# Image-by-image first normalisation in a mixture-of-experts and channel-attention kernel

**Profiler page.** The page is one execution under the profiler, slowest core; times in us unless marked ns, Lnnn a source line. Parts: engine busy times, 40 slices in busy tenths (PEclk is TensorE's granted clock), DMA queues, the critical chain, the costliest instruction groups (busy, mean ns, idle before and its releaser), DMA issues.

```text
span 110.9 us, 1753 instructions
## 1 busy us (share of the span) xinstructions
PE 102.5 (92%) x523; PEld 80.4 (72%) x524; DVE 79.7 (72%) x187; ACT 54.4 (49%) x117; POOL 55.2 (50%) x65
## 2 busy tenths in 40 slices
PE   5975997799999999999999999999989999999990
PEld 2234784657578888888888888899789779797780
DVE  0667568989737776686695782567998948999962
ACT  4037631238354266246337529464341847896620
POOL 2047979101514663584375467999722021539410
PEclk9999999999999999999999999999999999999999
DMA  3894053450000350440697000000000000000022
GB/s 90 248 312 164 0 157 126 89 204 0 0 0 0 80 204 3 102 182 0 206 422 318 0 6 0 0 0 0 3 0 0 0 6 3 0 0 0 0 95 95
DMA packets 3031, 8.64 MB, mean 78 GB/s; under 512 B 592, under 2 KB 1744, under 8 KB 2896
## 3 DMA queue, kind: packets, MB, share of 16 engines
q1 hardware_dynamic: 2736, 8.29, 21.8%
q10 hardware_dynamic: 288, 0.26, 0.7%
HBM read 8.03 MB, written 0.52 MB: 77 GB/s over the span
## 4 chain that ended last, share of the span: by engine, by line
PE 29%; DVE 27%; ACT 16%; issue 11%; POOL 7%; DMA 3%; SPq 2%; DVEq 1%; ACTq 1%; POOLq 0%
DVE h L951 15%; DVE ungated L942 7%; PE bank L685 6%; PE bank L609 6%; ACT w_hi L387 6%; PE bank L775 5%; ACT gelu L418 5%; POOL w_lo L276 4%; DMA w_raw<-w_moe 3%; PE bank L793 2%; PE bank L671 2%; ACT h_hi L387 2%; ACT wl_hi L387 2%; PE bank L816 2%; SPq L241 2%
## 5 line engine op out<-in xcount | busy, mean ns | idle before, releaser
L276 POOL TENSOR_TENSOR w_lo<-w_raw,w_hi 128x256 fp32r<-128x256 f32 (+1 forms) x33 | 34.9, 1067 | 32.8 <-ACT w_hi L387 32.2
L387 ACT ACTIVATE h_hi<-h 128x512 fp32r<-128x512 f32 (+1 forms) x18 | 10.5, 585 | 28.0 <-DVE h L951 28.0
L951 DVE TENSOR_TENSOR h<-ungated,gates 128x512 f32<-128x512 f32 (+1 forms) x18 | 19.6, 1096 | 1.5 <-DVE ungated L942 1.2
L609 PE MATMUL bank<-xn_hi,w_hi 128*128 128x512 f32 (+1 forms) x68 | 20.1, 376 | 0.0
L609 PE MATMUL bank<-xn_lo,w_hi 128*128 128x512 f32 (+1 forms) x68 | 19.6, 370 | 0.0
L609 PE MATMUL bank<-xn_hi,w_lo 128*128 128x512 f32 (+1 forms) x68 | 19.5, 368 | 0.0
L874 DVE TENSOR_TENSOR h_lo<-h,h_hi 128x512 fp32r<-128x512 f32 (+1 forms) x16 | 11.2, 697 | 10.6 <-ACT h_hi L387 10.5
L387 ACT ACTIVATE w_hi<-w_raw 128x512 fp32r<-128x512 f32 (+1 forms) x32 | 15.8, 512 | 0.3 <-DMA w_raw<-w_moe 0.3
L942 DVE TENSOR_TENSOR ungated<-gelu,bank 128x512 f32<-128x512 f32 (+1 forms) x18 | 11.3, 628 | 6.5 <-ACT gelu L418 5.9
L609 PEld LDWEIGHTS bank<-xn_hi,w_hi 128*128 128x128 f32 x68 | 12.0, 188 | 3.1 <-issue 1.1
L609 PEld LDWEIGHTS bank<-xn_hi,w_lo 128*128 128x128 f32 x68 | 12.2, 188 | 2.4
(11 more groups left out here) (129 smaller groups left out, 151.7 us busy)
## 6 DMA issues: line engine op xcount, KB each, us to landing
w_raw<-w_moe SPq DMA_DIRECT2D x7, 768.0 KB, 4.4
wl_raw<-w_attn SPq DMA_DIRECT2D x1, 1024.0 KB, 8.1
x_sb<-x SPq DMA_DIRECT2D x4, 128.0 KB, 2.2
w_raw<-w_moe SPq DMA_DIRECT2D x1, 512.0 KB, 4.3
w_raw<-w_moe SPq DMA_DIRECT2D x1, 256.0 KB, 3.2
out<-expo SPq DMA_DIRECT2D x2, 128.0 KB, 1.7
out<-expo ACTq DMA_DIRECT2D x2, 128.0 KB, 1.7
const_sb<-const SPq DMA_DIRECT2D x1, 151.0 KB, 2.9
```

The source lines that it names most:

```text
L276: nc.gpsimd.tensor_tensor(out_, whole, hi.bitcast(F32), ALU.subtract).then_inc(s, 1)
L387: copy = lambda out_, in_, **k: nc.scalar.activation(out_, in_, ACT.Copy, **k)
L609: last = mm(ps[:, cols], w, xx, start=(k == 0 and t == 0), stop=(k == 2 and t == CT - 1))
L951: tt_op(h[:, f, cols], ungated[:, s, f, cols], gates[:, bass.ds(e * T + cols.start, cols.stop - cols.start)], ALU.mult).then_inc(h_ready, 1)
```

**Old kernel.**

| What | Value |
|---|---|
| Device time, median of 3 runs | 112.91 us (112.72, 112.91, 114.16) |
| Span of the profiled execution (the profiled execution's own time) | 110.9 us |
| PE (TensorE) busy | 102.5 us, 92% |
| PE weight loads busy | 80.4 us, 72% |
| VectorE (DVE) busy | 79.7 us, 72% |
| ScalarE (ACT) busy | 54.4 us, 49% |
| GpSimd (POOL) busy | 55.2 us, 50% |
| PE busy from 24 to 80 us | 55.95 of 56.00 us |
| PE busy from 0 to 24 us | 19.75 us by the sum of its stretches |

**Task.**

```python
def _gn(v, G=32, eps=1e-05):        # groups of 8 channels, per image
    g = v.reshape(B_, G, C_ // G, H_, W_)
    m, s = mean(g), var(g)          # over channels of the group and positions
    return ((g - m) / sqrt(s + eps)).reshape(v.shape)

# block 0: mixture of 8 experts, 2 per token
logits = xn @ gate_w.T; probs = softmax(logits); top 2, renormalised -> combine
for e in range(8):
    h = gelu(xn @ w1[e].T) * (xn @ w3[e].T)
    out = out + combine[:, e:e + 1] * (h @ w2[e].T)
x = x + out
# block 1: channel attention over gn(x): 256 x 256 scores per image,
# the 9 largest of a row and the diagonal kept, softmax, times v, projection, bias
x = x + block1(_gn(x))
```

**Change tried.** The input comes in one load per image, on two queues (SyncE's and ScalarE's). The constants come in two loads, the matrix for the mean first. The first expert's w1 and w3 halves come in two loads. The statistics, means and variances of the first normalisation are taken for one image after the other. The second channel tile is centred by ScalarE. The low part of the first w3 is worked out by VectorE, not GpSimd. The first a/b unit runs all its passes on image 0, then on image 1, in 256 columns. The matmuls on zeros number 6 ahead, and 1, 1 and 2 between the steps; before there were 10, 2 and 4.

```diff
-WARM_EARLY, WARM_LATE = 10, 4
+WARM_EARLY, WARM_BETWEEN = 6, 2
...
-            return (0, B * CT) if rnd == 0 else (CT * (rnd - 1), CT * rnd)
+            return CT * (rnd % B), CT * (rnd % B + 1)
...
         def _(sp):
-            for q in range(B * CT):
-                b, t = q // CT, q % CT
-                sp.dma_start(x_sb[:, t, b, :], x_v[:, t, b, :]).then_inc(x_in[q], 16)
-            sp.dma_start(const_sb[:], const).then_inc(const_in, 16)
-
-            sp.dma_start(w_raw[:, 0, 0:WAB], w_moe[0:P, 0:WAB]).then_inc(w_first, 16)
+            sp.dma_start(x_sb[:, :, 0, :], x_v[:, :, 0, :]).then_inc(x_in[0], 16)
+            sp.dma_start(const_sb[:, 0:K_ID], const[:, 0:K_ID]).then_inc(mean_mat_in, 16)
+            for m in range(2):
+                half = slice(m * WAB // 2, (m + 1) * WAB // 2)
+                sp.dma_start(w_raw[:, 0, half], w_moe[0:P, half]).then_inc(w_first[m], 16)
...
+            sp.wait_ge(wb_lo, 1)
             load(2, 0)
...
         def _(pool):
...
-            pool.wait_ge(w_first, 16)
-            pool.wait_ge(wab_hi, 1)
-            w1, w3 = slice(0, WAB // 2), slice(WAB // 2, WAB)
+            inv_std(0)
+            w1 = slice(0, WAB // 2)
+            pool.wait_ge(w_first[0], 16)
+            pool.wait_ge(wa_hi, 1)
             low(w_lo[:, 0, w1], w_raw[:, 0, w1], w_hi[:, 0, w1], wa_lo)
-            for b in range(B):
-                inv_std(0, b)
-            low(w_lo[:, 0, w3], w_raw[:, 0, w3], w_hi[:, 0, w3], wab_lo)
+            inv_std(1)
...
-            y_lo(0, 0, 0)
             ab_lo(0, 0, 1)
-            y_lo(0, 0, 1)
+            y_lo(0, 0, 0)
             pool.wait_ge(w_in[1], loads_of(1, 1))
             ab_lo(1, 1, 0)
+            y_lo(0, 0, 1)
...
         def _(act):
+            act.dma_start(x_sb[:, :, 1, :], x_v[:, :, 1, :]).then_inc(x_in[1], 16)
+            act.dma_start(const_sb[:, K_ID:], const[:, K_ID:]).then_inc(const_in, 16)
...
+            centre(0, 0)
+            w1, w3 = slice(0, WAB // 2), slice(WAB // 2, WAB)
+            act.wait_ge(w_first[0], 16)
+            copy(w_hi[:, 0, w1], w_raw[:, 0, w1]).then_inc(wa_hi, 1)
+            norm_hi(0, 0)
+            act.wait_ge(w_first[1], 16)
+            copy(w_hi[:, 0, w3], w_raw[:, 0, w3]).then_inc(wab_hi, 1)
+            centre(1, 1)
+            act.wait_ge(gate_in, 16)
+            copy(gate_parts[:, :, 0, :], gate_sb[:].rearrange("p (t e) -> p t e", e=E)).then_inc(gate_hi_ready, 1)
+            norm_hi(1, 1)
             act.wait_ge(const_in, 16)
             copy(selector_r[:], selector).then_inc(selector_ready, 1)
             copy(neg_ident[:], ident, scale=-1.0).then_inc(negated, 1)
-            act.wait_ge(w_first, 16)
-            ab_hi(0, 0, 0, reused=False)
-            act.wait_ge(gate_in, 16)
-            copy(gate_parts[:, :, 0, :], gate_sb[:].rearrange("p (t e) -> p t e", e=E)).then_inc(gate_hi_ready, 1)
-            for b in range(B):
-                norm_hi(0, b)
...
             def first_ab():
...
                 for b in range(B):
-                    for m, ps in enumerate((a_ps[0], b_ps[0])):
+                    for m in range(2):
+                        pe.wait_ge((wa_hi, wab_hi)[m], 1)
                         for t in range(CT):
                             if m == 0:
                                 pe.wait_ge(xn_hi_ready[t], b + 1)
...
+                            part(b, m, 0, t)
+                    for m in range(2):
+                        pe.wait_ge((wa_lo, wb_lo)[m], 1)
                         for t in range(CT):
...
+                            part(b, m, 1, t)
+                    for t in range(CT):
+                        pe.wait_ge(xn_lo_ready, CT * b + t + 1)
+                        for m in range(2):
+                            last = part(b, m, 2, t)
...
             warm(WARM_EARLY)
-            pe.wait_ge(const_in, 16)
+            pe.wait_ge(mean_mat_in, 16)
             group_mean(0)
-            warm(2)
+            warm(1)
             group_var(0)
-            warm(WARM_LATE)
+            warm(1)
+            group_mean(1)
+            warm(WARM_BETWEEN)
+            group_var(1)
             first_ab()
...
         def _(dve):
...
-            for q in range(B * CT):
-                dve.wait_ge(x_in[q], 16)
-                nc.vector.bn_stats(stats[:, q, :], x_sb[:, q % CT, q // CT, :]).then_inc(stats_ready, 1)
-            for q in range(B * CT):
-                dve.wait_ge(stats_ready, q + 1)
-                channel_moments(q)
...
+            channel_stats(0, 0)
+            channel_stats(0, 1)
+            both_moments(0)
+            channel_stats(1, 0)
             norm_dev(0)
+            channel_stats(1, 1)
+            both_moments(1)
             norm_var(0)
-            for b in range(B):
-                centre(x_sb, 0, b, 0)
-                if b == 1:
-                    norm_hi(0, 0)
-                centre(x_sb, 1, b, 0)
-            norm_hi(0, 1)
-            for t in range(CT):
-                for b in range(B):
-                    norm_lo(0, t, b)
+            centre(x_sb, 0, 0)
+            norm_dev(1)
+            norm_hi(0)
+            norm_var(1)
+            centre(x_sb, 0, 1)
+            norm_lo(0, 0)
+            first_w3_low()
+            norm_hi(1)
+            norm_lo(0, 1)
+            norm_lo(1, 0)
+            norm_lo(1, 1)
```

More of the change, by code:

```diff
@@ L91, in build_program @@
         dev = sb("dev", [P, B * CT])
-        mean = sb("mean", [P, B * CT])
+        neg_mean = sb("neg_mean", [P, B * CT])
         variance = sb("variance", [P, B * CT])
@@ L161, in build_program @@
         acc_last = bank[4:6]
-        stat_bank = [bank[4], bank[4], bank[5]]
+        stat_bank = [bank[4], bank[5], bank[4], bank[5]]
         logit_bank, turn_bank, warm_bank = bank[4], bank[5], bank[3]
@@ L169, in build_program @@
         fin_bank = [[bank[6], bank[4]], bank[0:2]]
-        x_in = [sem(f"x_in{q}") for q in range(B * CT)]
+        x_in = [sem(f"x_in{b}") for b in range(B)]
+        mean_mat_in = sem("mean_mat_in")
         const_in, gate_in, bias_in, wl_in = sem("const_in"), sem("gate_in"), sem("bias_in"), sem("wl_in")
-        w_first = sem("w_first")
+        w_first = [sem(f"w_first{m}") for m in range(2)]
         w_in = [sem(f"w_in{s}") for s in range(3)]
@@ L180, in build_program @@
         var_ps, var_ready, rstd_ready = sem("var_ps"), sem("var_ready"), sem("rstd_ready")
-        centred_ready, xn_lo_ready = sem("centred_ready"), sem("xn_lo_ready")
+        centred_ready, centred_act, xn_lo_ready = sem("centred_ready"), sem("centred_act"), sem("xn_lo_ready")
         xn_hi_ready = [sem(f"xn_hi_ready{t}") for t in range(CT)]
@@ L190, in build_program @@
         gates_ready = [sem(f"gates_ready{k}") for k in range(2)]
-        wa_lo = sem("wa_lo")
+        wa_hi, wa_lo, wb_lo = sem("wa_hi"), sem("wa_lo"), sem("wb_lo")
         wab_hi, wab_lo, wy_hi, wy_lo = sem("wab_hi"), sem("wab_lo"), sem("wy_hi"), sem("wy_lo")
@@ L268, in _, with inv_std @@
         def _(pool):
-            def inv_std(rnd, b):
-                cols = slice(CT * b, CT * (b + 1))
+            def inv_std(rnd):
+                cols = slice(*rounds(rnd))
                 pool.wait_ge(var_ready, rnd + 1)
@@ L310, in _ @@
             pool.wait_ge(w_in[0], loads_of(0, 0))
+            ab_lo(0, 0, 1)
             y_lo(0, 0, 0)
-            ab_lo(0, 0, 1)
-            y_lo(0, 0, 1)
             pool.wait_ge(w_in[1], loads_of(1, 1))
             ab_lo(1, 1, 0)
+            y_lo(0, 0, 1)
             pool.wait_ge(gap_ready, 1)
@@ L342, in _ @@
             for b in range(B):
-                inv_std(1 + b, b)
+                inv_std(B + b)
             def v_low(b, et):
@@ L387, in _ @@
             copy = lambda out_, in_, **k: nc.scalar.activation(out_, in_, ACT.Copy, **k)
+            act.dma_start(x_sb[:, :, 1, :], x_v[:, :, 1, :]).then_inc(x_in[1], 16)
+            act.dma_start(const_sb[:, K_ID:], const[:, K_ID:]).then_inc(const_in, 16)
             nc.scalar.preload_act_table(ACT.Gelu)
             def norm_hi(rnd, b):
-                act.wait_ge(rstd_ready, (B if rnd else 0) + b + 1)
-                act.wait_ge(centred_ready, (B * CT if rnd else 0) + CT * (b + 1))
+                act.wait_ge(rstd_ready, rnd + 1)
+                if rnd < B:
+                    act.wait_ge(centred_act, rnd + 1)
+                else:
+                    act.wait_ge(centred_ready, B + CT * (b + 1))
                 copy(xn_hi[:, 1, b, :], centred[:, 1, b, :],
@@ L428, in gates_out, with centre @@
                 copy(gates[:, e * T:(e + 1) * T], gate_bank[0][:]).then_inc(gates_ready[0], 1)
+            def centre(rnd, b):
+                q = CT * b + 1
+                act.wait_ge(mean_ready, rnd + 1)
+                act.wait_ge(x_in[b], 16)
+                nc.scalar.activation(centred[:, 1, b, :], x_sb[:, 1, b, :], ACT.Identity,
+                                     bias=neg_mean[:, q:q + 1]).then_inc(centred_act, 1)
+            centre(0, 0)
```

(113 more changed lines are left out.)

**Effect.** Run time went up by 0.6%.

The kernel became slightly slower: 114.02 us median (113.45 to 114.58, 20 runs) against 113.23 us for the kernel before in the same session (112.59 to 115.58, 20 runs). The ratio is 1.006, with a 95% interval of 1.0033 to 1.0087. The two profiled executions differ by more, 112.8 against 110.9 us of span, since the profiled execution of the change is its longest run, and that of the kernel before one of its shorter ones (runs of 112.65 to 112.71 us have its span of 110.9). Ratios and their intervals come from fast runs alone, a few slower ones being left out, so they are not the quotients of the medians beside them. (A sum in the table ahead was off: PE's busy stretches from 0 to 24 us add up to 19.49 us, not 19.75.)

The account below looks back on a forecast made before the run. PE's nearly unbroken busy stretch was taken to bound the kernel, its start set by VectorE's normalisation. The terms 1.3 + 0.3 + 0.5 - 0.4 = 1.7 us, nearly all on the path, gave 111.2 us, between 110.2 and 112.5.

Parts of the forecast that it names:

- From the routing table on PE is never free, so time won before the logits is won at the end: Routing chain to kernel end: the chain holds PE until 20.06 us with 1.31 us idle; a microsecond won earlier should survive.
- The mean for one image, with its matrix ahead of the other constants, removes 1.3 us of VectorE's idle time: First normalisation: PE takes the mean without waiting for the whole constant block, at 5.53 us before; 1.3 us gained.
- One load per image delays the statistics by 0.4 us: Input loading: one load per image makes the first statistics, at 2.92 us before, start some 0.4 us later.
- VectorE has 0.3 us less to do: First normalisation: two centrings leave VectorE for ScalarE, one weight rest comes to it; about 0.3 us gained.
- Two narrow matmuls instead of three wide ones end the unit, 0.5 us less: After the last low part: two narrow matmuls replace three wide ones of 0.97 us together; 0.5 us gained.
- Fewer matmuls on zeros cost a few tenths, as VectorE leads: PE's warming ahead of the first mean: six matmuls instead of ten may leave PE idle and slow; a few tenths lost.
- The strongest way to a slower kernel is the slow pace through two experts, 115.5 us: First two experts: PE's 0.23 us matmuls take twice that, some 4 us more than is won; over 2% slower: chance 0.06.

**Why the prediction was wrong.**

The forecast was a gain of 1.7 us, to 111.2 us; the kernel became 0.8 us slower. The main cause is PE's pace. With the matmuls on zeros of the change PE runs the first a/b unit at the 1.2 GHz level, half its pace: 24 matmuls at 0.21 us, weight loads at 330 ns instead of 188, logits at 14.60 us instead of 13.08. The traced execution was never at the full pace before about 15 us. Ten of the 20 runs had a mean granted clock of 0.970, as a drop to 0.50 for 6.8 us makes it, and took much the same time as the ten others (medians 114.04 and 113.91 us). With the change left as it is and PE filled (ten matmuls on zeros instead of six ahead of the mean, four more ahead of the unit) the ratio to the kernel before went from 1.006 to 0.9987, 112.38 us beside 112.64. That only makes up the loss. With the first loads in their old form as well, and the matmuls on zeros spread anew, the ratio was 0.9951, 111.65 us beside 112.64. That is 0.6 us by the ratio and 1.0 by the medians, not the 1.7 that were forecast.

- *From the routing table on PE is never free, so time won before the logits is won at the end.* Right, and it holds for losses. In eight traces the span is 90.8 or 90.9 us more than the start of the table's turning. The change moved that start by +1.88 us: 1.52 at the logits' start and 0.37 until the unit behind them (2.07 us, 1.70 before), since the logits began at the slow pace. The span grew by 1.9 us.
- *The mean for one image, with its matrix ahead of the other constants, removes 1.3 us of VectorE's idle time.* Wrong. The first mean started at 5.61 us, against 5.53. Waiting for less gives nothing if the less arrives as late.
- *One load per image delays the statistics by 0.4 us.* Far too small: 1.58 us, from 2.92 to 4.50. Loads in the old form brought the start back to 3.3 us.
- *VectorE has 0.3 us less to do.* The last low part did end sooner, 11.73 us against 12.21, in spite of the late start; that is all that was won by the new order.
- *Two narrow matmuls instead of three wide ones end the unit, 0.5 us less.* Wrong, as PE and not VectorE ended the unit: from the last low part to the logits it took 2.87 us, before 0.87. The 0.5 us didn't come at the full pace either: with PE filled and the loads in their old form it took 1.02 us, PE working off its last groups of four one behind the other, 0.47 us each.
- *Fewer matmuls on zeros cost a few tenths, as VectorE leads.* This is the step that failed. At half pace the unit's 24 matmuls take over 5 us and reach past VectorE, so VectorE no longer leads: the price was 1.52 us at the logits' start, not a few tenths. The prediction saw the slow pace in the rows and priced it by the engine that led before, not by what the unit would take at that pace.
- *The strongest way to a slower kernel is the slow pace through two experts, 115.5 us.* The mechanism is the one that came, but it ended near 15 us, by the first logits, so it cost much less. The figure doesn't follow from its own words either: 4 us on top of the 112.9 of the kernel before is 116.9, on top of the forecast 115.2.

The Trainium skill, in "TensorE: Matmul & The Clock Gate", section "What's actually happening", has the clock start low and rise after PE was busy for a while, and says that one and the same kernel sees a different number of slow matmuls from run to run. These traces agree on the variation: with ten matmuls on zeros first and the same PE instructions up to 8.5 us, one execution had its full pace by 6.7 us, another only after 10.2, with PE busy nearly all the time from 1.18 us on.

Where the image came late, the traffic of two queues shows. DMA queues of the changed kernel from 3.3 to 4.3 us (packets, MB, share of 16 engines):

```profile
q10 hardware_dynamic: 242, 0.23, 65.8%
q1 hardware_dynamic: 201, 0.14, 43.3%
```

q1 is SyncE's queue, which carried image 0; q10 is ScalarE's. In this microsecond, shortly before image 0 landed, most bytes were those of image 1 and the other constants, not needed yet. The Trainium skill's page "DMA: Bandwidth & Descriptors", section "Issuing engines are not separate DMA queues", says that loads issued from different engines run on the same 16 DMA engines and interleave; these rows fit that. With the loads back in their old form, four of 128 KB on one queue, the statistics began at 3.29 us. The shared engines are not the whole delay: from 1.3 to 2.3 us the changed kernel moved 0.04 MB, all on q1, against 0.11 before. Whether the second queue or the size of 256 KB a load did more wasn't told apart.

What stays open: what it is in the stretch ahead of the unit that brings the pace or loses it. With more matmuls on zeros six of ten runs took the time of the full pace (112.11 to 112.40 us), but neither PE's busy time nor one idle stretch tells the cases apart. The kernel before had 1.51 us of idle ahead of its unit in the traced execution and kept its pace:

```profile
9.24 0.72 PE L637 MATMUL bank<-xn_hi,w_hi 128*128 128x256 f32 x4 [1.51 <-DVE xn_hi L905]
```

Open too is why the pace rises by 6.7 us in one execution and after 10 in another, and whether the runs of the kernel before with a clock of 0.982 to 0.985 dip in the same place; its trace has no dip.

**What to carry to other kernels.**

When a change makes the first stage shorter or sparser for PE, work out that stage twice, with PE's rows at full and at half pace, and see which engine then ends last. Matmuls on zeros are part of the schedule: when the waits between real matmuls move, they have to be laid out anew, up to the first real unit. Splitting the consumers of a load image by image wins only what its landing time allows, so read from the trace when the first part lands before and after the split: here two loads of 256 KB on two queues brought the first image 1.2 us later than four of 128 KB on one.

**What the runs showed of the hardware.**

- The granted clock of the record can say 1.00 while PE runs at half pace from the start of the kernel: 330 ns weight loads up to 14.4 us in the changed kernel's trace. Later drops are recorded, as 0.50.
- An idle stretch of 0.7 us, between small matmuls spread over the stretch ahead, was followed by a dip of the granted clock to 0.50 for 3.4 us while PE was fully busy. It isn't shown that the idle stretch alone does it: the kernel before was idle for 1.51 us there and its trace has no dip. With the changed kernel's input loads put back in the old form the low level lasted 6.8 us (7.8 to 14.7).
- VectorE slowed down beside GpSimd. Scaling 128x256 fp32 took 0.74 us while GpSimd's `w_lo` ran (from 8.31 us), and 0.35 us at 10.19, when GpSimd had only 0.14 us left to run. The change puts the scaling of image 0 right beside that `w_lo`:

```profile
8.31 0.73 POOL L277 TENSOR_TENSOR w_lo<-w_raw,w_hi 128x256 fp32r<-128x256 f32 x1
...
8.46 0.74 DVE L931 TENSOR_SCALAR xn_hi<-centred,rstd 128x256 fp32r<-128x256 f32 x1
...
10.19 0.35 DVE L931 TENSOR_SCALAR xn_hi<-centred,rstd 128x256 fp32r<-128x256 f32 x1
```
